# A convolution kernel whose 256 channels are worked on as four groups of 64, each group on all 128 lanes

### What does this kernel compute?

```python
# _gn(v): 32 groups of 8 channels, mean and variance over the group and all pixels
# C_LL = 16: the four bands of 16 channels each make the first 64 channels
ll = _dwconv(_haar_forward(a_ll)[0], w_ll, ((1, 1), (1, 1)))
p_ll = _haar_inverse(ll, z(ll), z(ll), z(ll), H, W)   # lh, hl, hh alike
y = jnp.concatenate([p_ll, p_lh, p_hl, p_hh, xp], axis=1)
return jax.nn.silu(y * scale + shift)                  # L0_conv

W = jax.nn.softplus(P) * mask + EPS * eye
return jnp.einsum('oi,bihw->bohw', W, x)               # L1_conv

x = x + L0_conv(_gn(x), ...)
x = x + L1_conv(_gn(x), ...)
```

### What was edited?

Each group of 64 channels now lies on all 128 lanes: the lower 64 lanes hold one block of pixels, the upper 64 lanes another block of the same channels. An image is four groups (A to D) of eight units of 128 lanes by 1024 pixels. Loads go by groups, two for a unit; statistics, scales and SiLU go group by group, and the constant matrix that adds up eight channels also adds the two halves. A result of 128 output channels by 1024 pixels is made of two halves in two PSUM banks: for each group one matmul reads the lower 64 lanes and one the upper 64. The weights are held twice, once for each half of the lanes. The first 64 channels (group A) run their Haar steps and their four SiLUs on all lanes. The edge corrections go from VectorE to GpSimd, VectorE's squares go to ScalarE, and VectorE makes 9 of an image's 32 evictions where it made 12. A store writes two runs of 512 pixels for each channel. The order in which the units, squares, evictions and loads follow one another is new.

```diff
+LANES = 64
+GROUPS = CHANNELS // LANES
+KIND = LANES // 4
...
+POS = HEIGHT // ROWS // 2
+PAIRS = POS // 2
...
+C_ORDER, D_ORDER = order(2, (0, 1, 4, 7, 2, 3, 5, 6)), order(3, (0, 1, 4, 7, 2, 3, 5, 6))
+A_ORDER, B_ORDER = [(0, q) for q in range(POS)], [(1, q) for q in range(POS)]
+UNITS = (B_ORDER[0:8] + A_ORDER[0:4] + C_ORDER[0:4] + A_ORDER[4:6] + C_ORDER[4:6] + A_ORDER[6:8] + C_ORDER[6:7] +
+    D_ORDER[0:2] + C_ORDER[7:8] + D_ORDER[2:8])
+NU = len(UNITS)
+READ = [1 + max(UNITS.index((0, 2 * pb + j)) for j in range(2)) for pb in range(PAIRS)]
+EVENTS = {3: 0, 10: 2, 21: 3, 29: 1, 31: 4}
...
+OUT_DVE = {4: [3], 6: [5], 8: [7, 8], 12: [11], 13: [12], 18: [17], 19: [19], 22: [22]}
+OUT_ACT = {2: [0], 3: [1, 2], 5: [4], 7: [6], 10: [9], 11: [10], 14: [13], 15: [14], 16: [15], 17: [16], 19: [18],
+    20: [20], 22: [21], 24: [23], 25: [24], 26: [25], 27: [26, 27], 29: [28], 30: [29], 31: [30]}
...
+EDGES_FROM = 1
...
         @block.sync
         def _(sp):
-            def load(t, k, image, wrap):
-                q = ROW_OF[k]
-                sp.dma_start(chunk_of(t, k, wrap), x_d[image, t * P:(t + 1) * P, q * CHUNK:(q + 1) * CHUNK]) \
-                    .then_inc(x_in[t][q], 16)
+            def load(g, q, image, wrap):
+                for lanes, c in ((low, 4 * (q // 2) + q % 2), (high, 4 * (q // 2) + q % 2 + 2)):
+                    sp.dma_start(xs[lanes, slot(g, q, wrap), :],
+                                 x_d[image, g * LANES:(g + 1) * LANES, c * CHUNK:(c + 1) * CHUNK]).then_inc(x_in[g][q], 16)
...
                 def store(s, m):
-                    q = ROW_OF[s]
-                    sp.wait_ge(emptied[m], n * NQ + (s + 1))
-                    sp.dma_start(out_d[n, m * P:(m + 1) * P, q * CHUNK:(q + 1) * CHUNK],
-                                 stage[:, m, :]).then_inc(stored[m], 16)
+                    q, h = AT[s // 2], s % 2
+                    sp.wait_ge(emptied[m], n * STEPS + (s + 1))
+                    sp.dma_start(out_d[n, q // 2, q % 2, h, m * P:(m + 1) * P],
+                                 stage[:, m, :].rearrange("p (l x) -> p l x", l=2)).then_inc(stored[m], 16)
...
+            for g, q in B_ORDER + A_ORDER[4:] + C_ORDER + D_ORDER:
+                load(g, q, 0, 0)
+            sp.wait_ge(scales_ready, 2)
+            for g, q in A_ORDER[0:4] + B_ORDER + A_ORDER[4:]:
+                load(g, q, 1, 1)
...
+            def period(n, wrap, products, prepares, after=True):
                 N = n + 1
-                for s in range(NQ):
-                    for m in range(2) if products else ():
-                        if not (isinstance(n, int) and n * NQ + s == 0):
-                            pe.wait_ge(emptied[m], n * NQ + s)
-                        for h in range(2):
-                            for t in range(2):
-                                last = pe.matmul(mm[m][:, h * HALF:(h + 1) * HALF],
-                                                 lhs[:, t, m * P:(m + 1) * P],
-                                                 xs[:, slot(t, s, wrap), h * HALF:(h + 1) * HALF],
-                                                 start=t == 0, stop=t == 1)
-                        last.then_inc(mm_done, 1)
...
+                for e in range(EVICTS):
+                    s, m = e // 2, e % 2
+                    q, h = AT[s // 2], s % 2
+                    if products and not (isinstance(n, int) and n * STEPS + s == 0):
+                        pe.wait_ge(emptied[m], n * STEPS + s)
+                    for g in range(GROUPS):
+                        if products:
+                            if e == 0:
+                                pe.wait_ge(own_ready, n * GROUPS + (g + 1))
+                                pe.wait_ge(cross_ready, n * GROUPS + (g + 1))
+                            for lanes, bank in ((low, 0), (high, 1)):
+                                last = pe.matmul(mm[m][:, bank * HALF:(bank + 1) * HALF],
+                                                 lhs[lanes, g, out_columns(g, m)],
+                                                 xs[lanes, slot(g, q, wrap), h * HALF:(h + 1) * HALF],
+                                                 start=g == 0, stop=g == GROUPS - 1)
+                            if g == GROUPS - 1:
+                                last.then_inc(mm_done, 1)
...
+                if g == 0:
+                    pb, j = q // 2, q % 2
+                    pixels = to.rearrange("p (i a j b) -> p a b i j", a=2, j=QW, b=2)
+                    act.wait_ge(edges_done, N * PAIRS + (pb + 1))
+                    for a in range(2):
+                        for c in range(2):
+                            k = 2 * a + c
+                            last = act.activation(pixels[:, a, c, :, :], u[:, pb % URING, QROWS * j:QROWS * (j + 1), :],
+                                                  ACT.Silu, scale=acts[:, k:k + 1], bias=acts[:, 4:5])
                 else:
+                    last = act.activation(to, chunk_of(g, q, wrap), ACT.Silu, scale=pas_s[:, g:g + 1],
+                                          bias=pas_b[:, g:g + 1])
+                last.then_inc(silu_done, 1)
+            def cross(n):
+                act.wait_ge(rm_ready, n + 1)
+                if not (isinstance(n, int) and n == 0):
+                    act.wait_ge(mm_done, n * EVICTS)
+                for g in range(GROUPS):
+                    of, _, rest = home(g)
+                    for lanes in (low, high) if g >= 2 else (low,):
+                        last = act.activation(lhs[lanes, g, rest], wt[of, g // 2, rest], ACT.Identity, scale=rs2[of, g:g + 1])
+                    last.then_inc(cross_ready, 1)
...
+            def edges(N, pb):
+                def add(lanes, rows, cols, j):
+                    v = u[lanes, pb % URING, rows, cols]
+                    return pool.tensor_scalar(v, v, edge_m[lanes, j:j + 1], 0.0, ALU.add, ALU.add)
...
+                last.then_inc(edges_done, 1)
...
+                            if pb == EDGES_FROM:
+                                pool.wait_ge(scales_ready, N * 4 + (1 + TURN[0]))
+                                pool.sem_inc(pair_begun, 1)
+                                for earlier in range(pb):
+                                    edges(N, earlier)
+                            if pb >= EDGES_FROM:
+                                edges(N, pb)
+                    if q < POS:
                         vertical(N, wrap, q, first)
...
+            def bn(N, wrap, item, chain):
+                g, q = item
+                dve.wait_ge(x_in[g][q], N * 32 + 32)
                 for h in range(2):
+                    last = dve.bn_stats(bnst[:, g % 2, 2 * q + h, :], chunk_of(g, q, wrap)[:, h * HALF:(h + 1) * HALF])
                 last.then_inc(dve_step, 1)
...
+                def across(to, of, pb, row, i, rows):
+                    return dve.scalar_tensor_tensor(out=cpad[to, pb % CRING, row:row + rows, 1:QW + 1],
+                                                    in0=pairs[of, 1, i:i + rows, :], scalar=sign_h[of, :],
+                                                    in1=pairs[of, 0, i:i + rows, :], op0=ALU.mult, op1=ALU.add)
...
+                last = across(both, both, pb, 1 + row, 0, QROWS)
+                if q % 2 == 0:
+                    last = across(low, high, pb, BROWS + 1, 0, 1)
+                    if pb > 0:
+                        last = across(high, low, pb - 1, BROWS + 1, 0, 1)
+                else:
+                    last = across(high, low, pb, 0, QROWS - 1, 1)
+                    if pb < PAIRS - 1:
+                        last = across(low, high, pb + 1, 0, QROWS - 1, 1)
                 last.then_inc(haar_done, 1)
...
+            def weights(N, chain, after):
...
+                rsqrt(chain, rs2[:, :], v, GROUPS, GN_EPS, GN_EPS, root)
+                dve.tensor_tensor(rm2[:, :], less_mean, rs2[:, :], ALU.mult).then_inc(rm_ready, 1)
+                if not (isinstance(N, int) and N == 0):
+                    dve.wait_ge(mm_done, N * EVICTS)
+                for g in range(GROUPS):
+                    of, own, rest = home(g)
+                    if g < 2:
+                        dve.tensor_scalar(lhs[high, g, rest], wt[of, g // 2, rest], rs2[of, g:g + 1], None, ALU.mult)
+                    for lanes in (low, high):
+                        last = dve.scalar_tensor_tensor(out=lhs[lanes, g, own], in0=wt[of, g // 2, own], scalar=rs2[of, g:g + 1],
+                                                        in1=eye2[of, :], op0=ALU.mult, op1=ALU.add)
+                    last.then_inc(own_ready, 1)
+            def bias_out(n, wrap, chain):
+                dve.wait_ge(bias_mm, n + 1)
+                small(chain, dve.tensor_copy(pt[:, 0:2], bias_place(0)))
+                dve.tensor_tensor(bias[:, wrap % 2, :], bias_place(1), pt[:, 0:2], ALU.add).then_inc(bias_ready, 1)
...
+                for i in range(NU):
+                    add_unit(N, wrap_n, i)
+                    event, before = EVENTS.get(i), EVENTS.get(i - 1)
```

(158 more changed lines are left out.)

512 lines of the change are left out of this document (200 added, 312 removed).

### What does the profiler show before the change?

The page is one execution under the profiler, slowest core; times in us unless marked ns, Lnnn a source line. Parts: engine busy times, 40 slices in busy tenths (PEclk is TensorE's granted clock), DMA queues, the critical chain, the costliest instruction groups (busy, mean ns, idle before and its releaser), DMA issues.

```text
span 2568.8 us, 26288 instructions
## 1 busy us (share of the span) xinstructions
PE 1929.6 (75%) x4384; PEld 835.9 (33%) x4384; DVE 2104.0 (82%) x4180; ACT 1800.2 (70%) x2274; POOL 1581.2 (62%) x1606
## 2 busy tenths in 40 slices
PE   0003979879697987978788896878788687879889
PEld 0001333333333333333333332333333333333334
DVE  4678898898989898898989898898989989898610
ACT  0275877858686785868688585868868586877833
POOL 2868668575767757576775756676585757668000
PEclk9999989989898998989899898989999898999999
DMA  7301766757575775757577575757757575766333
GB/s 276 131 0 57 245 222 229 253 175 270 184 257 205 253 258 172 260 182 261 197 246 261 180 266 175 255 192 262 254 189 263 187 257 194 252 230 229 147 123 156
DMA packets 150716, 539.73 MB, mean 210 GB/s; under 512 B 18560, under 2 KB 19456, under 8 KB 150528
## 3 DMA queue, kind: packets, MB, share of 16 engines
q1 hardware_dynamic: 150528, 537.87, 60.0%
HBM read 269.36 MB, written 268.44 MB: 209 GB/s over the span
## 4 chain that ended last, share of the span: by engine, by line
DVE 32%; POOLq 21%; POOL 16%; issue 14%; PE 11%; DMA 3%; ACT 2%; DVEq 1%; SPq 1%; ACTq 0%
POOLq L451 20%; POOL prod L452 11%; PE mm L288 11%; DVE bnst L543 8%; DVE cpad L555 6%; DVE xs L631 5%; DVE stage L647 3%; DMA out_x<-stage 3%; POOL lv L468 2%; POOL u L455 1%; DVE sm L505 1%; DVE st L577 1%; POOL lv L466 1%; ACT silu L356 1%; DVE u L614 1%
## 5 line engine op out<-in xcount | busy, mean ns | idle before, releaser
L288 PE MATMUL mm<-xs,lhs 128*128 128x512 f32 x4096 | 1880.7, 616 | 179.8 <-DVE stage L647 112.3
L288 PEld LDWEIGHTS mm<-xs,lhs 128*128 128x128 f32 x4096 | 787.7, 196 | 1236.9 <-issue 919.5
L455 POOL TENSOR_TENSOR u<-u,prod 128x512 f32<-128x512 f32 x512 | 662.5, 1294 | 42.7
L631 DVE SCALAR_TENSOR_TENSOR xs<-xs,silu 128x1024 f32<-128x1024 f32 x512 | 610.3, 1213 | 82.2 <-ACT silu L356 66.0
L543 DVE BATCH_NORM_STATS2 bnst<-xs 128x6 f32<-128x512 f32 x1024 | 634.3, 680 | 6.1 <-issue 5.5
L324 ACT ACTIVATE stage<-mm,bias 128x1024 f32<-128x1024 f32 x317 | 350.2, 1105 | 295.7 <-PE mm L288 244.5
L333 ACT ACTIVATE junk<-xs 128x1024 bf16<-128x1024 f32 x448 | 470.6, 1050 | 53.9 <-DVE xs L631 48.8
L466 POOL TENSOR_SCALAR lv<-xs,cn 64x512 f32<-64x512 f32 x256 | 179.8, 702 | 497.9 <-DVE cpad L555 229.3
L344 ACT ACTIVATE silu<-xs,pas 64x1024 f32<-64x1024 f32 x256 | 298.2, 1196 | 211.5 <-DVE xs L631 130.4
L452 POOL TENSOR_SCALAR prod<-cpad,taps 128x512 f32<-128x512 f32 x512 | 371.4, 725 | 88.0 <-issue 88.0
L356 ACT ACTIVATE silu<-u,acts 64x512 f32<-64x512 f32 x512 | 370.2, 765 | 17.7 <-DVE u L614 15.4
(11 more groups left out here) (62 smaller groups left out, 386.4 us busy)
## 6 DMA issues: line engine op xcount, KB each, us to landing
xs<-in_x SPq DMA_DIRECT2D x512, 512.0 KB, 4.9
out_x<-stage SPq DMA_DIRECT2D x512, 512.0 KB, 3.3
stage<-in_P_t SPq DMA_DIRECT2D x1, 256.0 KB, 2.9
stage<-in_mask_t SPq DMA_DIRECT2D x1, 256.0 KB, 3.2
stage<-in_eye_t SPq DMA_DIRECT2D x1, 256.0 KB, 4.1
cn<-in_consts SPq DMA_DIRECT2D x1, 130.5 KB, 2.3
bnst<-in_gamma SPq DMA_DIRECT2D x2, 0.5 KB, 5.7
bnst<-in_gamma SPq DMA_DIRECT2D x2, 0.2 KB, 5.0
```

The lines of the kernel that those rows point to most:

```text
L288: last = pe.matmul(mm[m][:, h * HALF:(h + 1) * HALF], lhs[:, t, m * P:(m + 1) * P], xs[:, slot(t, s, wrap), h * HALF:(h + 1) * HALF], star ...
L455: last = pool.tensor_tensor(acc, acc, prod[:, :, :], ALU.add)
L631: dve.scalar_tensor_tensor(out=x1, in0=x1, scalar=1.0, in1=silu[:, buffer * CHUNK:(buffer + 1) * CHUNK], op0=ALU.mult, op1=ALU.add, accum_ ...
```

### What were the times without the change?

| quantity | before |
|---|---|
| time, median of 3 runs | 2570.72 us (2567.74 to 2573.32) |
| profiled execution: time, span | 2570.94 us, 2568.8 us |
| busy: PE, DVE, ACT, POOL | 75%, 82%, 70%, 62% of the span |
| granted TensorE clock, mean | 0.936 of full speed |
| DMA: bytes, mean rate | 539.73 MB, 210 GB/s |
| chain that ended last | DVE 32%, POOLq 21%, POOL 16%, issue 14%, PE 11% |

### Did it help?

Slower: a run takes 4.1% more time than it did.

| | before | after |
|---|---|---|
| time, median of 4 runs | 2569.23 us | 2675.14 us (2670.07 to 2681.95) |
| ratio | | 1.0413, 95% interval 1.0379 to 1.0446 |
| profiled execution: time, span | 2570.94, 2568.8 us | 2670.07, 2668.1 us |
| busy PE, DVE, ACT, POOL | 75, 82, 70, 62% | 76, 71, 64, 52% |
| DMA engines' share, bytes | 60.0%, 539.73 MB | 70.2%, 540.39 MB |

The kernel is 4% slower. The last two rows come from TensorE's timeline, by the small matmuls that make the bias ahead of each image: from 232.11 to 2450.71 us before and from 186.62 to 2552.51 us after, with fifteen distances between sixteen images in each. Fifteen times 9.8 us make 147 us; the start gives 45 back.

The account below looks back on a forecast made before the run. TensorE and VectorE together were taken to bound the period: 117.5 + 4 + 16.4 = 138 us an image, from 147.9. Fifteen periods save 150 us, the start a few, some given back: 2,420 us, range 2,340 to 2,560.

Parts of the forecast that it names:

- 117.5 us of products: TensorE, each image: products keep 117.5 us if each pair of 64-row matmuls takes the time of one 128-row matmul.
- 4 us of small matmuls: TensorE, each image: about 4 us for statistics and bias, added to the products.
- a pause of 16.4 us between images: TensorE between images: stands still while last chunks, sums, root and new weights are made; stays near 16 us.
- 2 KB stores and twice the load issues: Transfers: stores in 2 KB pieces and twice the load issues, for which the forecast gives some time back.
- The way to slower that was named: TensorE: a pair's 64-row matmuls do not overlap, 235 + 20 us an image, about 4,290 us; chance of slower 0.16.
- VectorE was said to lose 177 us: VectorE: 297 us less work, about 120 us of added small operations; net 177 us, 11 an image.
- half of 174.8: VectorE's Haar step: running on all lanes takes off half of its 174.8 us.
- ScalarE was said to lose about 160: ScalarE: loses half of 370.2 and about 143 us of other SiLUs, gains 64 squares and 51 evictions; some 160 less.
- half of 370: ScalarE's SiLUs of the Haar part: lose half of their 370.2 us.
- GpSimd stayed off the path: GpSimd: takes the edge adds (53 us), its vertical step is halved, and it does not come onto the path.
- The period was put at 138 us: Steady part: 117.5 + 4 + 16.4 = 138 us an image, TensorE's bound and about VectorE's new pace.
- The start was said to gain a few us: Start of the kernel: gains a few us, as the first SiLU waits for 64 channels.

### Why was the prediction wrong?

The forecast was 2,420 us, faster, from a range of 2,340 to 2,560 us. The kernel took 2,675 us, 4.1% more than before (2,569 us).

**The main cause.** Each load now writes 64 lanes. In the first load of x, with the DMA engines fully busy in both kernels, the kernel before moved 407 GB/s and the changed one 244. With each pair of loads made into one of the same bytes to all 128 lanes (of other channels than the products need, so that only its time counts), the kernel took 2,469 us, 0.958 of the kernel before: the narrow loads and their doubled number cost 8.7% (1.0413/0.9581). With twice as many loads as that, but each still to 128 lanes, it took 2,515 us, so about 6.6% belongs to the lanes (1.0413/0.9771) and at most 2% to the number of issues and smaller pieces. The Trainium skill, page "SBUF — State Buffer", section on door 1, the DMA port swizzle, says that lanes 0 to 63 reach only 8 of the 16 ports through which DMA enters, and lanes 64 to 127 the other 8. The runs agree in direction; the measured rates, 236 to 288 GB/s against 387 to 411, are above the half that eight ports would give, with loads to both halves of the lanes in flight. That the ports are the reason is shown by no run.

**How it came onto the path.** All loads and stores go through one queue. The changed kernel frees its buffers four units at a time and asks for 2 MB at once, ahead of a store. From the first load issue to the landing of that store it took 12.7 us (median); in the kernel before, with 1 MB ahead, 7.5 us. With the same eight loads to 128 lanes it was 11.0 us, and with four loads of twice the size 10.6 us. ScalarE waited 336 us for stores (150 and 114 us with those loads, none before), VectorE 94 us (37 before), and TensorE 293 us for evictions (170 before). Images followed one another after 157.7 us; with four full-lane loads in a go after 144.9. The same narrow loads put into the kernel before, which asks for 1 MB at a time, cost only 0.5%.

**The step that failed.** The period was forecast as 117.5 us of products, 4 us of small matmuls and a pause of 16.4 us between images, 138 us. This sum has no term for TensorE's waits for evictions within an image. They were 11.5 us in the kernel before, and the sum let them go without a reason; in the changed kernel they were 19.6 us, largely as the evictions waited for stores behind the loads (10.9 us with full-lane loads). The products took 123.9 us, mostly by the granted clock: 19.5 us of an image's products ran at 1.2 GHz and not at 2.4, against 8.6 us before. The pause and the other waits for statistics and weights were 11.0 us, less than the 16.4 forecast. With 3.2 us of small matmuls that is 157.7 us. Behind this lies the transfers' part: the prediction named 2 KB stores and twice the load issues, gave them a few us over all, and had no term for loads that write only 64 lanes. The stores' 2 KB pieces were harmless: with 4 KB pieces the kernel took 2,674 us. The way to slower that was named, pairs of matmuls that do not overlap, did not happen: sixteen instructions of 64 rows take 3.70 us, as eight of 128 rows did, and with the time at half the clock counted as half, an image's products took 113.7 us against 113.2.

**What held.** VectorE was said to lose 177 us and lost 211 (2104.0 to 1893.4); the Haar step on all lanes took 69 us where half of 174.8 was said. ScalarE was said to lose about 160 and lost 103: its four SiLUs of the Haar part, on all lanes with half the elements each, took 260 us where half of 370 was said. There the number of instructions stayed and only their length fell (765 to 555 ns for 512 and 256 elements a lane), while VectorE's Haar step has half as many instructions. GpSimd stayed off the path: its share of the chain that ended last, its sequencer's part included, fell from 37% to 3%. With full-lane loads the whole came to 2,469 us, inside the range.

**What was off beside the main cause.** The period was put at 138 us; with full-lane loads it was still 144.9: 120.1 us of products, 3.2 of small matmuls, 10.9 of waits for evictions and 10.6 of waits for statistics and weights. There neither TensorE (505.7 of 600 us) nor VectorE (488.5) is full, and 114 us of waits for stores are left on ScalarE. So of the 19.7 us that an image took beyond the forecast, 12.8 come with the narrow loads and their number, and 6.9 would have been missed without them. The start was said to gain a few us; the bias of the first image began at 187 us in place of 232, 45 us sooner. Most of that is the first SiLU, which began at 58.8 us in place of 97.6, as it needs the statistics of 64 channels and not of 128. That the run with full-lane loads came within 50 us of the forecast is partly luck: the unforeseen gain at the start made up for about half of the 104 us (15 times 6.9) that its periods took beyond the sum.

**Another order in the queue did not help.** With the loads handed out one unit at a time between stores, ScalarE's waits for stores fell from 336 to 35 us, but VectorE waited 496 us for loads and the kernel took 2,735 us. With full-lane loads the same spreading made it 2,683 us in place of 2,469. What stays open is how a schedule that frees buffers in smaller steps would do; it was not tried. Nor was a queue of their own for the loads, or a form of the load that brings both blocks to all lanes in one transfer at the full rate. The runs with full-lane loads show what narrow loads cost, not that a kernel with right results can be had at 2,469 us.

### What carries over to other kernels?

When a layout splits a tile's lanes, look at what it does to the loads and not only at the engines: check the GB/s of a stretch in which the DMA engines are fully busy and only loads run. In a queue shared by loads and stores, look at the time from the first load issue to the landing of the store behind it; here it grew from 7.5 us with 1 MB of loads ahead to 12.7 us with 2 MB of narrow ones. When a sum of terms is made for a period, put it beside the period before the change: here the sum by the rows of before gave 138 us for a period of 147.9 us, and the missing 10 us were the waits for evictions that later grew. Engines that get idler after a change (VectorE from 82% to 71%) while the time grows point to a wait that the busy shares do not show.

### What did the runs show of the hardware?

- Loads to 64 lanes: 236 to 249 GB/s in the first load of the changed kernel and of that with 4 KB stores, 281 to 288 in that with the loads spread and in the kernel before with its loads split by lanes; to 128 lanes 394 to 411 GB/s, and 387 to 390 with pieces of 2 KB in transfers of 256 KB. The DMA share was 0.99 to 1.05 in all of them, so the share alone does not tell a slow transfer from a fast one. A packet of 4 KB took 236 to 286 ns to 64 lanes and 162 to 164 ns to 128.
- A transfer of 128 lanes and 512 KB whose source has an outermost dimension of 2 ran at 52 GB/s in the first load, with a DMA share of 0.17 (two engines' time of data packets), and made the kernel 2.6 times slower.
- Two float32 matmuls of 64 rows on the two halves of the lanes, into two PSUM banks, overlap: sixteen instructions in 3.70 us, against eight of 128 rows in the same time.
- Stores in runs of 2 KB or 4 KB made no difference clear of the spread: 2675 and 2674 us.
- An ACTIVATE with SiLU took 765 ns for 512 elements a lane on 64 lanes and 555 ns for 256 elements a lane on 128 lanes.
